# A second graph layer that lays weighted rows down in source-block order and sums them in SBUF

**Profile.** How to read it: one execution, slowest core, us unless ns; L and a number is a source line. 1 busy time by engine, 2 the same in 40 slices (tenths; PEclk the granted TensorE clock), 3 DMA queues, 4 the chain that set the end, 5 groups by cost and what they waited for, 6 DMA issues and landing times.

```text
span 12890.0 us, 211645 instructions
## 1 busy us (share of the span) xinstructions
PE 8337.1 (65%) x44603; PEld 7483.8 (58%) x44604; DVE 7016.9 (54%) x23275; ACT 4217.1 (33%) x13862; POOL 9047.2 (70%) x7204
## 2 busy tenths in 40 slices
PE   5677777777777777777745555555556555555555
PEld 2666666666666666666635555555555555555555
DVE  4666766666667666666773333333333333333334
ACT  1444444444444444444422222222222222222221
POOL 2666666666666666666648888888888888888884
PEclk8777777777777777777766666666666666666667
DMA  6555555555555555555523333333333333333335
GB/s 180 149 144 143 150 147 144 147 147 145 145 147 150 146 147 146 147 145 146 145 50 35 35 35 35 35 35 35 35 35 35 35 35 35 35 35 35 35 35 119
DMA packets 1699863, 1209.78 MB, mean 94 GB/s; under 512 B 749995, under 2 KB 1471983, under 8 KB 1699023
## 3 DMA queue, kind: packets, MB, share of 16 engines
q0 software_dynamic: 634368, 675.42, 32.6%
q1 hardware_dynamic: 1013840, 503.68, 15.2%
q10 hardware_dynamic: 51072, 25.69, 0.7%
HBM read 924.83 MB, written 279.22 MB: 93 GB/s over the span
## 4 chain that ended last, share of the span: by engine, by line
DMA 22%; POOL 19%; issue 19%; another core or an unknown queue 14%; DVE 10%; PE 8%; ACT 5%; DVEq 3%; ACTq 0%; SPq 0%; POOLq 0%
DMA part_scratch<-kve,idx 21%; POOL part_scratch L603 19%; ACT wv L853 4%; DVE y_all L1136 2%; PE bank L678 2%; PE bank L697 1%; DVE acc L1269 1%; DVEq L371 1%; PE bank L688 1%; DVE ohT L1129 1%; PE bank L670 1%; DVE kve L1122 1%; DVEq L273 1%; DVE alpha L1143 1%
## 5 line engine op out<-in xcount | busy, mean ns | idle before, releaser
L603 POOL DMA_INDIRECT part_scratch<-kve,idx x3232 | 5133.3, 1588 | 1057.3 <-issue 866.5
L556 POOL DMA_INDIRECT kv<-kv_scratch,took x3520 | 3583.8, 1018 | 2516.9 <-issue 1288.0
L755 PE MATMUL bank<-ident,kv 128*128 128x128 f32 x3232 | 752.7, 377 | 2404.6 <-DVE ohT L1358 2315.5
L1384 DVE TENSOR_TENSOR idx<-kv,twins 128x4 int32<-128x4 f32 x808 | 131.2, 162 | 3627.9 <-DMA part_scratch<-kve,idx 3627.9
L755 PEld LDWEIGHTS bank<-ident,kv 128*128 128x128 f32 x3232 | 489.9, 188 | 2581.7 <-ACT kv L934 2228.3
L853 ACT ACTIVATE wv<-tables,weights 128x65 f32<-128x65 f32 x7040 | 1771.1, 337 | 4.8 <-PE bank L697 4.8
L765 PE MATMUL bank<-ohT,oh 128*128 128x128 f32 x6464 | 1644.0, 434 | 152.9 <-DVE oh L1350 142.9
L678 PE MATMUL bank<-We,featT 96*128 96x128 f32 x7040 | 1234.1, 331 | 670.7 <-ACT featT L860 553.7
L765 PEld LDWEIGHTS bank<-ohT,oh 128*128 128x128 f32 x6464 | 1407.9, 321 | 427.8 <-DVE oh L1350 363.0
L678 PEld LDWEIGHTS bank<-We,featT 96*128 96x128 f32 x7040 | 1119.0, 241 | 748.3 <-ACT featT L860 598.0
L941 ACT ACTIVATE oh<-bank 128x512 f32<-128x512 f32 x808 | 482.5, 597 | 3270.6 <-PE bank L765 3270.6
(11 more groups left out here) (166 smaller groups left out, 9755.8 us busy)
## 6 DMA issues: line engine op xcount, KB each, us to landing
kve<-nodes_scratch SPq DMA_DIRECT2D x880, 256.0 KB
feat<-in_edge_attr_dram SPq DMA_DIRECT2D x880, 96.0 KB
kv<-kv_scratch,took POOLq DMA_INDIRECT x3520
qb<-q_scratch SPq DMA_DIRECT2D x880, 64.0 KB
part_scratch<-kve,idx POOLq DMA_INDIRECT x3232
part_scratch<-zrow SPq DMA_DIRECT2D x220, 128.0 KB
feat<-in_edge_attr_dram SPq DMA_DIRECT2D x880, 32.0 KB
kv<-part_scratch ACTq DMA_DIRECT2D x56, 448.0 KB, 6.0
```

The costliest lines, as they stand in the source:

```text
L556: pool.indirect_dma_start(kv[:, k, g, :], None, kv_d, bass.IndirectOffsetOnAxis(ap=took[:, j, g, 0:1].bitcast(I32), axis=0)).then_inc(s_ga ...
L603: pool.indirect_dma_start(part_d[g], bass.IndirectOffsetOnAxis(ap=idx[:, k, g:g + 1], axis=0), sum_ring[:, k, g, :], None, compute_op=ALU. ...
L755: op = pe.transpose(banks[0][:, g * P:(g + 1) * P], taken[:, st.k, 0, g:g + 1].to_broadcast([P, P]), ident[:, :])
```

**Old kernel.**

| | before |
|---|---|
| median of 3 runs | 12872.74 us (12861.3 to 12882.59) |
| profiled execution, its span | 12891.81 us, 12890.0 us |
| busy PE / DVE / ACT / POOL | 65% / 54% / 33% / 70% |
| layer 2 in the 40 slices | from slice 21 on: POOL 8 tenths, DVE 3, DMA 3, 35 GB/s |
| granted TensorE clock | 7 tenths in layer 1, 6 tenths in layer 2 |

**Task.**

```python
x = layernorm(x + attention_layer(x, src, dst, edge_attr, node_vec))   # layer 1
gathered = edge_weight[:, None] * x[dst]                               # layer 2
agg = segment_sum(gathered, src, 12500)                                # src is in random order
x = layernorm(x + agg @ W.T + b)
```

**Patch.** Source blocks replace the four partial sums. Before layer 1 VectorE and TensorE count, in each of six parts of the tiles, the edges of every source block (`h_oh`, a histogram). In layer 2 each edge gets the next free row of its block in `msg_d` (`count_stage`, `rank_stage`); a weighted row with its source number as a 129th column goes there by a plain scatter. As soon as a part is laid down (from round 26 of 101 on, eight steps each), its rows are read back in order, 256 at a time, three such segments beside each step, turned into block sums by a one-hot product and added to `acc1` in SBUF. After the last step 15 rounds of 24 segments remain. The twin search, the clearing of `part_d` and its loads are gone.

```diff
+def turns_of(begin, per, loops, tiles, blocks):
+    found, first, step = [], 0, 0
+    while first < tiles:
+        i = begin + step // per
+        end = tiles if i >= loops else min(32 * (i - 5), tiles)
...
+        steps = -(-(end - first) // 2) + blocks - 1
+        found.append((first, end - first, step, steps))
...
+    BEGIN = 26
+    PER = SEGMENT * UNROLL1
...
+    RING1, MT, BR = 4, 6, 3
...
             def scatters(i):
...
-                    for g in range(G):
-                        wait(pool, s_scat[g], 16 * st.s)
-                        pool.nop(nofuse=True)
-                        pool.indirect_dma_start(part_d[g], bass.IndirectOffsetOnAxis(ap=idx[:, k, g:g + 1], axis=0),
-                                                sum_ring[:, k, g, :], None, compute_op=ALU.add).then_inc(s_scat[g], 16)
+                    pool.nop(nofuse=True)
+                    for g in range(G):
+                        pool.indirect_dma_start(msg_d, bass.IndirectOffsetOnAxis(ap=idx[:, k, g:g + 1], axis=0),
+                                                sum_ring[:, k % RING1, g, :], None).then_inc(s_scat[k % RING1], 16)
...
+            def row_load(st):
+                wait(sp, s_inblk, st.before(KS))
+                sp.dma_start(blk_row[0:NB, st.k, :], blk_d[bass.ds(st.s * (G * P), G * P)].rearrange("(a n) -> a n", a=1)
+                             .to_broadcast([NB, G * P])).then_inc(s_msg[st.k], 16)
+            def seg_loads(i, k):
...
+                    wait(sp, s_sagg, sg.before(MT))
+                    sp.dma_start(mt[:, sg.slot(MT), :, :], msg_pairs[bass.ds(within(rows[b], TRASH // 2 - P), P), :, :]).then_inc(s_took[sg.slot(MT)], 16)
...
+            def rank_stage(st):
...
+                    op = pe.matmul(banks[0][:, g:g + 1], found1[0:NB, st.k % 2, g * P:(g + 1) * P], ones[0:NB, 0:1], start=True, stop=True)
+            def agg1_stage(sg):
...
+                for a in range(2):
+                    op = pe.matmul(banks[SEG_BANKS[sg.slot(BR)]][:, 0:P], mt[:, sg.slot(MT), a, 0:C], seg_oh[:, sg.slot(RING1), a, :],
+                                   start=(a == 0), stop=(a == 1))
...
+            def count_stage(st):
...
+                dve.tensor_tensor_scan(ranks[0:NB, st.k % 2, :], ones[0:NB, 0:1].to_broadcast([NB, G * P]), in_blk[0:NB, st.k % 2, :], since,
+                                       ALU.mult, ALU.add).then_inc(s_carry, 1)
+            def found_stage(st):
...
+                dve.tensor_tensor(found1[0:NB, st.k % 2, :], ranks[0:NB, st.k % 2, :], in_blk[0:NB, st.k % 2, :], ALU.mult).then_inc(s_pos, 1)
...
+            def seg_onehot(sg):
...
+                dve.tensor_tensor(seg_oh[:, sg.slot(RING1), :, :], irow[:, :].unsqueeze(1).to_broadcast([P, 2, P]),
+                                  seg_rel[:, sg.slot(2 * BR), :].unsqueeze(2).to_broadcast([P, 2, P]), ALU.is_equal).then_inc(s_soh, 1)
+            def seg_add(sg):
+                here = acc1[:, bass.ds(seg_blk[sg.b // SEGMENT][sg.b % SEGMENT] * P, P)]
+                dve.wait_ge(s_sagg, sg.q + 1)
+                wait(dve, s_sadd, sg.q)
+                dve.tensor_tensor(here, here, banks[(4, 5, 7)[sg.slot(BR)]][:, 0:P], ALU.add).then_inc(s_sadd, 1)
...
+            for j in range(H_CHUNKS):
+                n = min(P, THIST - j * P)
+                wait(dve, s_hmm, j - 1)
+                dve.tensor_tensor(h_oh[j % 2][0][:, 0:n, :], h_lo[:, j * P:j * P + n].unsqueeze(2).to_broadcast([P, n, 16]),
+                                  irow[:, 0:16].unsqueeze(1).to_broadcast([P, n, 16]), ALU.is_equal)
...
```

More of the change, by code:

```diff
@@ L32 @@
 PI = float(np.pi)
+SEGMENT = 3
 PI_BELOW = float(np.nextafter(np.float32(PI), np.float32(0)))
+def turns_of(begin, per, loops, tiles, blocks):
[3 more added lines that the diff above has]
+        end = tiles if i >= loops else min(32 * (i - 5), tiles)
+        assert end > first
+        steps = -(-(end - first) // 2) + blocks - 1
+        found.append((first, end - first, step, steps))
+        first, step = end, step + steps
+    return found
 def build(nc, x, src, dst, attr, weight, node_vec, time_w, time_b, Wq, bq, Wk, bk, Wv, bv, We, Wskip, bskip, W1, b1, out):
@@ L95, in build @@
         b1b = sb("b1b", [P, C])
-        earlier = sb("earlier", [P, P])
-        spare = sb("spare", [P, 1])
-        zrow = sb("zrow", [P, C])
+        ident_b = sb("ident_b", [P, P], BF16)
+        jump = sb("jump", [P, NCHUNKS])
+        carry = sb("carry", [P, 1])
+        mid = sb("mid", [P, 1])
+        trash = sb("trash", [P, RING1 * G])
+        at_seg = sb("at_seg", [P, NT_R])
         minus_id = sb("minus_id", [ROWS, ROWS])
@@ L101, in build, with room @@
         none_yet = sb("none_yet", [1, 1])
[L104 to L108, removed]
+        VS = 2 * ROUND
+        QS = 4
+        arena = sb("arena", [P, (NB + 1) * P])
+        taken_up = [0]
+        def room(n):
+            taken_up[0] += n
+            return arena[:, taken_up[0] - n:taken_up[0]]
+        tables = arena[:, 0:COLS * 4].rearrange("p (t a) -> p t a", a=4)
+        src_t, dst_t, wt_t, srcf_t = (tables[:, :, a] for a in range(4))
+        vR = room(VS * G * HEADS * HB).rearrange("p (s g h c) -> p s g h c", s=VS, g=G, h=HEADS)
+        base_of = room(STEPS)
+        node_of = room(STEPS)
+        turns = room(BATCH * G * TD).rearrange("p (b t) -> p b t", t=TD)
+        wv = room(2 * G * HEADS * HB).rearrange("p (s g h c) -> p s g h c", s=2, g=G, h=HEADS)
+        qb = room(QS * C).rearrange("p (s c) -> p s c", s=QS)
+        took = room(VS * G * 4).rearrange("p (s g a) -> p s g a", s=VS, g=G)
+        acc1 = arena
+        assert taken_up[0] <= (NB + 1) * P and COLS * 4 <= (NB + 1) * P
         blk_i = sb("blk_i", [1, STEPS], I32)
@@ L335, in rounds, with second, at1, seg @@
             body(loops - 1)
+        def second(eng, body):
+            body(-1, True, False)
+            body(0, True, False)
+            with eng.Fori(1, BEGIN - 1) as i:
+                body(i, True, False)
+            body(BEGIN - 1, True, True)
+            body(BEGIN, True, True)
+            with eng.Fori(BEGIN + 1, LOOPS1 - 1) as i:
+                body(i, True, True)
+            body(LOOPS1 - 1, True, True)
+            body(LOOPS1 - 1, False, True)
+            with eng.Fori(LOOPS1, ENDS - 1) as i:
+                body(i, False, True)
+            body(ENDS - 1, False, True)
+        def at1(i, k, *stages):
+            for stage_of, ahead in stages:
+                st = Step1(i, k + ahead)
+                if exists(st, STEPS1):
+                    stage_of(st)
+        def seg(i, k, b, ahead, pairs, stage_of):
+            st = Step1(i, k + ahead)
+            first, end = (BEGIN, LOOPS1) if pairs else (LOOPS1, ENDS)
+            if not isinstance(st.s, int) or UNROLL1 * first <= st.s < UNROLL1 * end:
+                stage_of(Segment(st, b))
+        class Segment:
+            def __init__(self, st, b):
+                self.b = SEGMENT * st.k + b
+                self.q = PER * (st.i - BEGIN) + self.b
+                self.i = st.i
+            def slot(self, n):
+                return self.b % n
+            def use(self, slots):
+                return PER // slots * (self.i - BEGIN) + self.b // slots + 1
+            def before(self, n):
+                return self.q - n + 1
         def table_rounds(eng, one):
@@ L373, in several, with ring_of @@
             return list(found)
+        def ring_of(st):
+            if isinstance(st.i, int):
+                return (st.i & 7) * CHUNK + G * st.k
+            return within((st.i & 7) * CHUNK + G * st.k, RING_T - G)
         def within(value, most):
@@ new lines, in seg_loads, with loads1 @@
+            def seg_loads(i, k):
+                q = PER * (i - BEGIN) + SEGMENT * k
+                rows = several(mybir.EngineType.SP, seg_row_i[0:1, bass.ds(q, SEGMENT)], TRASH // 2 - P)
+                for b in range(SEGMENT):
+                    sg = Segment(Step1(i, k), b)
+                    wait(sp, s_sagg, sg.before(MT))
+                    sp.dma_start(mt[:, sg.slot(MT), :, :], msg_pairs[bass.ds(within(rows[b], TRASH // 2 - P), P), :, :]).then_inc(s_took[sg.slot(MT)], 16)
+            def loads1(i, pairs, segs):
+                if segs and pairs:
+                    done = 16 * G * (UNROLL1 // RING1) * (i - 1)
+                    freed = Step1(i, ROWS_AHEAD).before(KS)
+                    if not isinstance(i, int):
+                        done, freed = sp.compute_val(done), sp.compute_val(freed)
+                    for slot in range(RING1):
+                        sp.wait_ge(s_scat[slot], done)
+                for k in range(UNROLL1):
+                    if pairs:
+                        at1(i, k, (row_load, ROWS_AHEAD))
+                    if k == UNROLL1 - 1 and pairs and (not isinstance(i, int) or i + 2 < NCHUNKS - 1):
+                        chunk_load(i + 2)
+                    if segs:
+                        seg_loads(i, k)
@@ new lines, in _ @@
+            ROWS_AHEAD = 10
```

(151 more changed lines are left out.)

433 lines of the change are left out of this document (253 added, 180 removed).

**After the run.** Run time went up by 5.7%.

The changed kernel takes 13609.34 us (median of 8 runs, 13585.59 to 13622.4) against 12871.94 us for the kernel before (8 runs): 1.0568 of its time, 95% interval 1.0557 to 1.058. It is slower; 11900 us, and faster, had been forecast.

The account below looks back on a forecast made before the run. The prediction took GpSimd's scatters to bound layer 2, which would fall from 6110 to 5120 us; 12873 - 990 + 130 - 50 = 11960, taken as 11900 us, 8 times in 10 between 11250 and 12550.

Parts of the forecast that it names:

- The scatter's price: Layer 2: a plain scatter costs about the first layer's gather, 1.015 us; four a step take 4.5 to 5.3, say 5.0 us.
- The way to slower that was named: Layer 2: writing by index, not adding, costs the 1.586 us; steps stay at 7.5 us, about 13250 us; slower 0.09.
- The first 208 steps: Layer 2, steps without segments: VectorE needs about 3.3 us, GpSimd sets the pace at 5.0 us, 1040 us in all.
- The 600 steps with segments: Layer 2, three segments beside each step: VectorE about 5.4 us, 6.2 us with loads and waits, 3720 us in all.
- the smaller terms: Segments alone after layer 2's steps 360 us, histogram about 130 us more, last layer norm about 50 us less.
- The clock: TensorE's clock may rise, so 11900 us was taken instead of 11960 us.
- The histogram: Ahead of the first gather: counting source blocks, 25 one-hots of about 3 us and small passes, adds about 130 us.
- the segments left at the end: After layer 2's steps: 360 segments alone, about 1.0 us each, 360 us.
- the closing layer norm: Last layer norm, outside layer 2: it loses its loads and saves about 50 us.

**Why the prediction was wrong.**

The main cause of the slowdown is the order in which TensorE and VectorE hand work to each other in a step of layer 2. Each has one fixed order, and they wait for each other in a ring: VectorE's offsets, then TensorE's row, sum and rank products (5.35 us to their end in the trace), then VectorE's segment sums, row numbers and scan (3.02 us) up to the next offsets. That ring makes a step 8.4 us where the trace was followed, 8.55 us on average, against 7.57 us of the kernel before. Moving VectorE's offsets ahead within its step, with the same instructions, brought the kernel from 1.0568 to 0.9984 of the time before and steps with segments from 8.55 to 7.31 us. And with three of the four scatters left out but the order kept, the kernel still took 1.023 of the time before, with steps of 6.42 us without segments and 7.92 us with them. With the same single scatter and the offsets moved ahead the steps without segments took 3.75 us; TensorE's granted clock was 0.50 in both.

Point by point:

- **The scatter's price: right.** A plain scatter was put at the gather's 1.015 us and a step's four at 5.0 us. It took 0.991 us on average with gaps of 0.3 us; four at the median of 0.962 us make 5.06 us. The way to slower that was named, that writing by index costs the 1.586 us, did not happen.
- **The first 208 steps: wrong.** "GpSimd still sets the pace" at 5.0 us a step, 1040 us in all, had been forecast. They took 6.49 us each, 1350 us. TensorE was busy 252.70 of 400 us, VectorE 188.65, GpSimd 234.75: none was full.
- **The 600 steps with segments: wrong, and this is the term that failed.** They were sized by the busiest engine, VectorE at 5.4 us of work (its own terms, 3.3 and 2, add up to 5.3) and 6.2 us with waits, 3720 us in all. VectorE's work was even less, 4.7 us, and TensorE's 6.2 us was as forecast, but a step took 8.55 us, 5128 us in all. The two terms together are 1718 us over, about the whole miss of 1709 us; the smaller terms nearly cancel.
- **The step of reasoning.** A sum per engine gives a lower bound of a step. It is reached only if no engine waits for a result that another makes late in the same step. Here it was argued from busy times alone, without following one step's results through both orders. That an engine's sum can be reached was shown when the ring was cut and the scatters cut to two: without segments a step fell to 3.78 us with TensorE busy for 397.62 of 400 us; with segments it fell to 5.51 us, VectorE being the fullest with 669.40 of 800 us.
- **TensorE's capacity and the rows read back: not the cause.** With half of the segment products left out a step with segments took 8.33 us, TensorE's busy time in it falling from 6.2 to 5.6 us; with a quarter of the rows read back 8.50 us.
- **The clock: not as hoped.** 60 us had been taken off because TensorE's clock might rise. In layer 2 it fell: 0.66 was granted before (8000 to 11000 us), 0.50, that is 1.2 GHz, in the steps without segments after and 0.60, a mix of 1.2 and 2.4 GHz, in those with them. TensorE's part of the ring was measured at these clocks; what the ring would take at 2.4 GHz no run shows.
- **What stood beside it: right.** The histogram delays the first gather from 229.7 to 339.2 us, 110 us against 130; the segments left at the end take 318 us against 360; the closing layer norm saves about 50 us as forecast.

The Trainium skill, "Trainium Architecture — The Big Picture", section "Inside one NeuronCore", says that the engines run in parallel, each on its own instruction stream, and meet only through semaphores. The trace agrees and shows the other side of it: between 10000 and 11000 us of the changed kernel TensorE waited 180.2 us for VectorE's offsets and VectorE 260.4 us for TensorE's segment products.

A second limit lies close under the first. With the offsets early and all four scatters, steps without segments stayed at 6.42 us; with two scatters they fell to 3.78 us. Neither the ring alone nor the scatters alone could be removed with much effect there: each by itself holds 6.4 us. Why four scatters hold the others above GpSimd's own 5.06 us was not settled. Where the time goes is seen: between 7000 and 7800 us, with the offsets early and four scatters, ScalarE waited 472.3 us in 62 times before its read of the rank products, for no releaser that the profile knows; with two scatters 6.9 us in 2 times, and with one never.

**What to carry to other kernels.**

When work is moved beside a stage, follow one step's results through every engine's fixed order before adding busy times: the longest way from a result back to itself, divided by the steps it spans, bounds the step as much as the fullest engine does. What another engine waits for belongs early in the step, what nobody waits for late; such a move cost no instruction here and was worth 5.8% of the time of the kernel before. When two limits lie close together, take away both at once in one run, or each experiment alone says that its limit is not the one.

**What the runs showed of the hardware.**

**Results that are seen late beside many scatters.** With four scatters a step and the offsets early, VectorE and ScalarE often go on long after TensorE's last recorded product. In the timeline of that kernel the rank products end at 7449.56; ScalarE's read of their bank (L1168) and VectorE's next row numbers come 7.8 to 7.9 us later, and the profile knows no releaser ("remote"). The last line sums such waits of ScalarE from 7000 to 7800 us:

```profile
7447.73 1.83 PE L982 MATMUL bank<-ones,featT 98*128 98x1 f32 x8 [5.14 <-ACT kv L1168]
...
7457.40 0.69 DVE L1699 TENSOR_TENSOR featT<-y_all,kv 98x512 f32<-98x512 f32 x1 [0.87 <-remote]
7457.44 0.18 ACT L1168 ACTIVATE kv<-bank 128x4 f32 x1 [8.15 <-remote]
...
ACT kv L1168 <- remote: 472.3, 62, 13.1
```

With one scatter in the original order the delay behind a segment product was 0.15 us. What holds the signal was not found.

**A full TensorE at half clock.** With the offsets early and two scatters, TensorE was busy for all but 2.4 of 400 us in the steps without segments and was granted 0.50, that is 1.2 GHz; in the steps with segments it was less full and got 0.83, a mix of both levels.

```profile
6900.00:7300.00 400.00, 397.62 (x2096) 393.97 (x2094) 316.55 (x748) 199.34 (x1156) 201.74 (x209) 0.50 0.20 63
9500.00:10300.00 800.00, 652.33 (x4595) 602.08 (x4594) 669.40 (x1882) 427.78 (x2010) 305.02 (x287) 0.83 0.44 115
```

The Trainium skill, "TensorE: Matmul & The Clock Gate", section "What's actually happening", says that the clock follows how busy TensorE has been, and that a busy one gets 2.4 GHz. The first of these rows differs, and the measurement decides: recorded busy time alone did not bring the full clock. The kernel before shows the same from the other side: in its layer 2 TensorE was busy for 1777.70 of 3000 us and was granted 0.66, more than the changed kernel's 0.60 with 582.88 of 800 us.

```profile
8000.00:11000.00 3000.00, 1777.70 (x7924) 1553.37 (x7924) 1182.78 (x6351) 675.41 (x2381) 2516.87 (x1586) 0.66 0.40 35
```
